# Transformer layer with attention and a mixture of experts: w1 and w3 loaded behind the first inputs and cast mostly ahead of step 0, finer loads and transfers, the last down products by tile

## What was changed

The f32 copies of w1 and w3 get storage of their own (`raw_all`), which later serves `res`, `x1t1` and `ct1`; w1 is loaded right behind the first inputs and w3 behind the first row moves. Their casts move from steps 24 to 31 to steps -6 to 8 (four of the six thirds ahead of step 0), and the subtractions from steps 25 to 32 to steps 7 to 32. The first inputs are issued in another order and in halves over two queues. In the opening of batch 1 the turned products are copied out by ScalarE (`take_opened`) and multiplied by the sine on GpSimd (`turn_second`), VectorE keeping the two cosine products; one near copy goes from ScalarE to VectorE; v of batch 1 comes two steps earlier; five idle matmuls are added at step -5. The gate rows come in four transfers a batch (1, 1, 2 and 4 chunks) where there were two (4, 4) and three (1, 2, 5). The down products of the last three chunks run tile by tile, with a bank of their own for tiles 1 to 3, so that statistics, root and store of the last layer norm go by tile and by half.

```diff
-ITEM_BETWEEN = {2: ("ta", 3), 3: ("tb", 1), 6: ("te", 1), 8: ("ct", 1)}
-ITEM_AFTER = {3: ("tc", 1), 5: ("td", 1), 11: ("y1", 0)}
+ITEM_BETWEEN = {2: [("ta", 3)], 3: [("tb", 1)], 6: [("te", 1)], 8: [("ct", 1)]}
+ITEM_AFTER = {3: [("tc", 1)], 5: [("td", 1)], 11: [("y1", 1), ("y1", 2), ("y1", 3)]}
 
 
 def items_of_chunk(n):
-    return [items[n] for items in (ITEM_BETWEEN, ITEM_AFTER) if n in items]
+    return ITEM_BETWEEN.get(n, []) + ITEM_AFTER.get(n, [])
...
 WEIGHT_AT = {2: [1], 3: [2], 4: [3], 5: [4, 5], 6: [6], 7: [7], 8: [8], 13: [10], 15: [11], 16: [12],
              18: [13, 14, 15, 16, 17]}
 DOWN_AT = {2: [0], 3: [1], 4: [2], 5: [3], 6: [4, 5], 7: [6], 8: [7], 9: [8], 12: [9], 14: [10], 16: [11], 17: [12],
-           18: [13, 14, 15, 16, 17]}
+           18: [13, 14]}
+TAIL = (15, 16, 17)
 LAST_CHUNK = max(*DOWN_AT, *WEIGHT_AT)
 RING = 3
 
@@ -145,21 +146,24 @@
     return sum(not is_shared(k) and (k in WEIGHT_ON_VECTOR) == (m in WEIGHT_ON_VECTOR) for k in range(m))
 
 
-WARM = 14
-CHOSEN_PARTS = [[(0, 4), (4, 8)], [(0, 1), (1, 3), (3, 8)]]
+WARM, WARM_AT = 14, {-5: 5}
+CHOSEN_PARTS = [[(0, 1), (1, 2), (2, 4), (4, 8)], [(0, 1), (1, 2), (2, 4), (4, 8)]]
 S_BUFS, A_BUFS = 3, 6
 
 PIECES = 3
 PIECE = NC1 * P // PIECES
-HIGH_AT = {24: (0, 0), 25: (0, 1), 26: (0, 2), 29: (1, 0), 30: (1, 1), 31: (1, 2)}
-LOW_AT = {25: (0, 0), 26: (0, 1), 27: (0, 2), 30: (1, 0), 31: (1, 1), 32: (1, 2)}
+HIGH_AT = {-6: [(0, 0), (0, 1)], -5: [(0, 2)], -1: [(1, 0)], 3: [(1, 1)], 8: [(1, 2)]}
+LOW_AT = {7: (0, 0), 12: (0, 1), 17: (0, 2), 22: (1, 0), 27: (1, 1), 32: (1, 2)}
 XB_AT = {18: 0, 21: 1}
 
-OPENING_AT = {-9: (0, "v"), -8: (1, "ks"), -7: (1, "q"), -6: (1, "qs"), -5: (1, "k"), -1: (1, "v")}
-ROPE_AT = -5
+OPENING_AT = {-9: (0, "v"), -8: (1, "ks"), -7: (1, "qs"), -6: (1, "q"), -5: (1, "k"), -3: (1, "v")}
+TAKE_AT = {-7: "ks", -6: "qs"}
+TAKEN_NO = {name: n + 1 for n, name in enumerate(TAKE_AT.values())}
+TURN_AT = {-7: "ks", -6: "qs"}
+ROPE_AT = {-6: "q", -5: "k"}
 SPLIT_AT = {-3: (0, 0), -2: (1, 0), -1: (0, 1), 0: (1, 1), 1: (0, 2), 2: (1, 2)}
 ROUND_AT = {-2: (0, 0), -1: (1, 0), 0: (0, 1), 1: (1, 1)}
-COPY_V_AT = 0
+COPY_V_AT = -2
...
         ot2 = sb("ot2", [P, T])
-        ct = [sb(f"ct{b}", [NEXP, T]) for b in range(B)]
-        x1t = [sb(f"x1t{b}", [P, T]) for b in range(B)]
+        raw_all = sb("raw", [P, 2 * NC1 * P])
+        raw = [raw_all[:, n * NC1 * P:(n + 1) * NC1 * P] for n in range(2)]
+        ct = [sb("ct0", [NEXP, T]), raw_all[0:NEXP, 3 * T:4 * T]]
+        x1t = [sb("x1t0", [P, T]), raw_all[:, 2 * T:3 * T]]
         xh = [sb(f"xh{b}", [P, T], F32R) for b in range(B)]
         xl = [sb(f"xl{b}", [P, T], F32R) for b in range(B)]
-        res = [sb(f"res{b}", [P, TT, E]) for b in range(B)]
+        res = [raw_all[:, b * T:b * T + T].rearrange("p (t e) -> p t e", t=TT) for b in range(B)]
...
-        raw = [weighted_all[:, n * NC1 * P:(n + 1) * NC1 * P] for n in range(2)]
...
-            return psO[:, P * t:P * t + P] if b == 0 or t < 2 else ring_bank("y1", 0)[:, P * (t - 2):P * (t - 2) + P]
+            return psO[:, P * t:P * t + P] if b == 0 or t == 0 else ring_bank("y1", t)[:, 0:P]
...
-            sp.dma_start(xt[0][:, :], xt_in[:, 0:T]).then_inc(xt_loaded[0], 16)
-            sp.dma_start(near_table[:, :], near_in).then_inc(near_table_loaded, 16)
+            sp.dma_start(table[:, :], small_in).then_inc(small_loaded, 16)
+            sp.dma_start(xt[0][0:HALF, :], xt_in[0:HALF, 0:T]).then_inc(xt_loaded[0], 16)
+            sp.dma_start(near_table[0:HALF, :], near_in[0:HALF, :]).then_inc(near_table_loaded[0], 16)
             sp.dma_start(cos[:, :], cos_in).then_inc(cos_loaded, 16)
             sp.dma_start(bits[:, :, :].rearrange("p a n -> p (a n)"), bits_in.bitcast(BF16)).then_inc(bits_loaded, 16)
             sp.dma_start(xt[1][:, :], xt_in[:, T:2 * T]).then_inc(xt_loaded[1], 16)
+            sp.dma_start(raw[0], w1_in).then_inc(raw_loaded[0], 16)
...
             move_rows(sp, 0, 0, 2, False)
             set_ones(1)
+            sp.dma_start(raw[1], w3_in).then_inc(raw_loaded[1], 16)
             load_mrows(0)
...
-            sp.wait_ge(rope_ready[0], 2 * B)
-            sp.wait_ge(rope_ready[1], 2 * B)
+            sp.wait_ge(rope_ready[0], 3)
+            sp.wait_ge(rope_ready[1], 3)
+            sp.wait_ge(turned_ready[0], 1)
+            sp.wait_ge(turned_ready[1], 1)
             sp.wait_ge(v_ready, B)
             sp.dma_start(wp[:, :], wproj).then_inc(wp_loaded, 16)
             load_mrows(4)
-            sp.dma_start(raw[0], w1_in).then_inc(raw_loaded[0], 16)
             load_mrows(5)
-            sp.dma_start(raw[1], w3_in).then_inc(raw_loaded[1], 16)
             load_mrows(6)
             sp.dma_start(w2c[:, :], w2_in).then_inc(w2_loaded, 16)
             load_mrows(7)
...
                         if b == 0:
-                            dst = (qs, ks)[part][0][HALF * half:HALF * half + HALF, :, :].rearrange("p a n -> p (a n)")
-                            dst = dst.bitcast(F32).rearrange("p (c n) -> p c n", n=T)
+                            dst = (qs, ks)[first // 4][0][HALF * half:HALF * half + HALF, :, :].rearrange("p a n -> p (a n)")
+                            dst = dst.bitcast(F32).rearrange("p (c n) -> p c n", n=T)[:, first % 4:first % 4 + end - first, :]
                         else:
                             dst = flat[HALF * half:HALF * half + HALF, first:end, :]
                         sp.dma_start(dst, rows.broadcast_to([HALF, end - first, T])).then_inc(chosen_loaded[b][part], 16)
...
-            sp.dma_start(ov[1][:, TT // 2:TT, :], res[1][:, TT // 2:TT, :]).then_inc(out_stored, 16)
-            sp.wait_ge(out_stored, 16 * 3)
+            sp.dma_start(ov[1][:, 3:4, :], res[1][:, 3:4, :]).then_inc(out_stored, 16)
...
+            def turn_second(name):
+                side = names.index(name) // 2
+                pool.wait_ge(taken, TAKEN_NO[name])
+                pool.wait_ge(roped_ready[side], 1)
+                nc.gpsimd.tensor_tensor(rope_sin[:, side, :], opened[:, side, :], sin[:, :], ALU.mult).then_inc(turned_ready[side], 1)
...
+                if s in TURN_AT:
+                    turn_second(TURN_AT[s])
                 if s in SPLIT_AT:
                     split(1, *SPLIT_AT[s])
...
-            root(3, 2)
+            for half in range(2):
+                pool.wait_ge(spread_ready, 4 + half)
+                tiles = slice(2 * half, 2 * half + 2)
+                nc.gpsimd.tensor_tensor(rstd[2][:, tiles], var[:, tiles], minus_half[:, tiles], ALU.pow).then_inc(rstd_ready, 1)
 
         @block.scalar
         def _(act):
-            act.dma_start(table[:, :], small_in).then_inc(small_loaded, 16)
+            act.dma_start(xt[0][HALF:P, :], xt_in[HALF:P, 0:T]).then_inc(xt_loaded[0], 16)
+            act.dma_start(near_table[HALF:P, :], near_in[HALF:P, :]).then_inc(near_table_loaded[1], 16)
             act.dma_start(wqk[:, :], wqk_in).then_inc(wqk_loaded, 16)
+            act.dma_start(chooser[:, :, :, :].rearrange("p n a m -> p (n a m)"), chooser_in.bitcast(BF16)).then_inc(chooser_loaded, 16)
             act.dma_start(sin[:, :], sin_in).then_inc(sin_loaded, 16)
-            act.dma_start(chooser[:, :, :, :].rearrange("p n a m -> p (n a m)"), chooser_in.bitcast(BF16)).then_inc(chooser_loaded, 16)
             act.dma_start(wv[:, :], wv_in).then_inc(wv_loaded, 16)
...
                 nc.scalar.copy(qs[0][:, pair, :], NEAR_BANK[pair][0]).then_inc(near_copied, 1)
-                nc.scalar.activation(ks[0][:, pair, :], NEAR_BANK[pair][1], ACT.Identity, bias=ones_row).then_inc(near_copied, 1)
+                if pair:
+                    nc.scalar.activation(ks[0][:, pair, :], NEAR_BANK[pair][1], ACT.Identity, bias=ones_row).then_inc(near_copied, 1)
...
+            def take_opened(name):
+                act.wait_ge(opening_product, OPENING_NO[1, name])
+                i = names.index(name)
+                nc.scalar.activation(opened[:, i // 2, :], OPENING_BANK[1][name], ACT.Identity,
+                                     bias=bcol[:, i:i + 1]).then_inc(taken, 1)
...
+                if s in TAKE_AT:
+                    take_opened(TAKE_AT[s])
                 take_items(ITEM_AT_STEP.get(s, ()))
                 if ("te", 0) in ITEM_AT_STEP.get(s - 1, ()):
                     exp_logits(0)
-                if s in HIGH_AT:
-                    n, piece = HIGH_AT[s]
+                for n, piece in HIGH_AT.get(s, ()):
...
+            act.wait_ge(res_ready[1], 2)
+            act.dma_start(ov[1][:, 2:3, :], res[1][:, 2:3, :]).then_inc(out_stored, 16)
...
-                    for half in range(2):
-                        last = nc.tensor.matmul(psO[:, 0:2 * P] if half == 0 else bank[:, 0:2 * P], identf[:, :],
-                                                x1[1][:, 2 * half:2 * half + 2, :], start=True, stop=False)
+                    for t in ((0, 1) if n == 1 else (n,)):
```

(113 more changed lines are left out.)

## The computation

```python
x = layernorm(x + attention(x))       # x: (16, 512, 128), f32, 8 cores x 2 batches
x = layernorm(x + experts(x))

def attention(x):                      # 16 heads of 8 channels, causal
    q, k, v = split(x @ Wqkv + bqkv)
    q, k = rope(q), rope(k)            # x * cos + turned(x) * sin
    p = softmax(causal(q @ k.T * 8 ** -0.5))
    return (p @ v) @ Wproj + bproj

def experts(x):                        # 16 experts of 64, 4 chosen in 2 of 4 groups
    c = gate(x)                        # (tokens, 16), 0 where not chosen
    h1, h3 = x @ w1[e], x @ w3[e]      # for each expert e
    y = sum over e of (silu(h1) * h3 * c[:, e]) @ w2[e]
    return y + (silu(x @ ws1) * (x @ ws3)) @ ws2
```

## Where the time went without the edit

| | |
|---|---|
| time, median of 2 runs | 164.53 us (164.49 to 164.58) |
| the profiled execution | 165.58 us, span of its slowest core (core 6) 163.8 us |
| spans of the cores | 158.7 to 163.8 us |
| mean granted TensorE clock | 0.903 to 0.933 of full (core 6: 0.912) |
| TensorE, weight loads | busy 137.4 us (84%), 83.0 us (51%) |
| VectorE, ScalarE, GpSimd | busy 99.1 us (61%), 79.2 us (48%), 77.6 us (47%) |
| DMA | 12.44 MB, mean 76 GB/s |

### One profiled run, no edit

How to read it: one execution, slowest core, us unless ns; L and a number is a source line. 1 busy time by engine, 2 the same in 40 slices (tenths; PEclk the granted TensorE clock), 3 DMA queues, 4 the chain that set the end, 5 groups by cost and what they waited for, 6 DMA issues and landing times.

```text
span 163.8 us, 3147 instructions; the slowest of 8 cores (158.7 to 163.8 us)
## 1 busy us (share of the span) xinstructions
PE 137.4 (84%) x1165; PEld 83.0 (51%) x1165; DVE 99.1 (61%) x205; ACT 79.2 (48%) x154; POOL 77.6 (47%) x130
## 2 busy tenths in 40 slices
PE   6696996487999999999967997993989979998850
PEld 2231633355354454545523423582979867886840
DVE  6079559966798988987960125331483816635631
ACT  0315800359497777889778256721119422262001
POOL 8603823729555446839799113005369060715011
PEclk9998579967799999999996569999699999999998
DMA  4860380100235424040400000099300006990002
GB/s 65 220 220 0 96 208 4 28 24 4 52 88 162 113 104 134 23 147 0 152 0 4 0 4 0 22 232 210 59 0 4 2 10 163 216 200 4 0 0 64
DMA packets 9616, 12.44 MB, mean 76 GB/s; under 512 B 1680, under 2 KB 6224, under 8 KB 9592
## 3 DMA queue, kind: packets, MB, share of 16 engines
q1 hardware_dynamic: 8176, 10.92, 26.4%
q10 hardware_dynamic: 1424, 1.31, 3.0%
HBM read 8.75 MB, written 0.59 MB: 57 GB/s over the span
## 4 chain that ended last, share of the span: by engine, by line
PE 50%; DVE 16%; ACT 13%; issue 11%; DMA 4%; POOL 3%; POOLq 1%; DVEq 0%; ACTq 0%
PE psO L946 11%; ACT probs L712 7%; PE psR L933 7%; PE psO L996 5%; PE psA L896 5%; DMA table<-in_small 4%; PE psR L774 4%; PE psA L903 3%; PE psA L765 2%; PE psA L763 2%; PE psA L764 2%; PE psR L996 2%; PE psR L769 2%; DVE rope_cos L1029 2%; DVE sh L1248 1%
## 5 line engine op out<-in xcount | busy, mean ns | idle before, releaser
L712 ACT ACTIVATE probs<-psR 128x512 f32<-128x512 f32 x80 | 43.0, 604 | 20.4 <-PE psR L933 20.4
L555 POOL TENSOR_SCALAR_AFFINE_SELECT probs<-probs 128x512 f32<-128x512 f32 (+1 forms) x40 | 21.9, 548 | 28.1 <-ACT probs L712 22.8
L946 PE MATMUL psO<-probs,v 128*18 128x512 f32 (+3 forms) x256 | 25.6, 481 | 0.0
L896 PE MATMUL psA<-ks,qs 64*128 64x128 bf16 (+3 forms) x128 | 21.5, 324 | 3.3 <-DVE mx L1063 1.5
L933 PE MATMUL psR<-qs,ks 64*128 64x384 bf16 (+3 forms) x128 | 21.7, 327 | 2.4 <-ACT probs L712 2.0
L733 ACT ACTIVATE silus<-psA 128x512 f32<-128x512 f32 x18 | 10.6, 597 | 25.7 <-PE psA L765 25.7
L1063 DVE TENSOR_REDUCE mx<-psA 128x2 f32<-128x1024 f32 x16 | 19.6, 1225 | 4.2 <-PE psA L903 3.8
L903 PE MATMUL psA<-bits 64*128 64x64 bf16 (+1 forms) x256 | 18.9, 214 | 0.0
L996 PE MATMUL psO<-w2c,a 128*128 128x128 f32 x96 | 13.9, 284 | 5.0 <-POOL a L430 3.9
L933 PEld LDWEIGHTS psR<-qs,ks 64*128 64x128 bf16 x128 | 6.4, 97 | 22.9 <-ACT probs L712 10.1
L903 PEld LDWEIGHTS psA<-bits 64*128 64x128 bf16 x256 | 14.6, 101 | 5.4 <-issue 1.3
(11 more groups left out here) (150 smaller groups left out, 252.0 us busy)
## 6 DMA issues: line engine op xcount, KB each, us to landing
probs<-bounce_c SPq DMA_DIRECT2D x2, 640.0 KB, 8.7
qs<-parts SPq DMA_DIRECT2D x12, 96.0 KB, 2.4
a<-in_w SPq DMA_DIRECT2D x2, 576.0 KB, 4.1
qs<-bounce_c SPq DMA_DIRECT2D x2, 512.0 KB, 6.6
ks<-bounce_c SPq DMA_DIRECT2D x2, 512.0 KB, 9.8
ks<-parts SPq DMA_DIRECT2D x9, 96.0 KB, 2.2
w2c<-in_w SPq DMA_DIRECT2D x1, 576.0 KB, 3.9
xt<-in_xt SPq DMA_DIRECT2D x2, 256.0 KB, 8.0
```

The source lines that it names most:

```text
L555: nc.gpsimd.affine_select(out=at, in_=at, compare_op=ALU.is_ge, fill=0.0, base=0, pattern=pattern, channel_multiplier=-1).then_inc(causal_ ...
L712: nc.scalar.activation(probs[:, j % 2, 2 * u + half, :], ring_bank("b", 2 * s + half)[:, :], ACT.Exp, scale=SCALE).then_inc(ring_freed_act, 1)
L896: nc.tensor.matmul(slot[:, T * half + at:end], qs[b][rows, pair, P * qt:P * qt + P], ks[b][rows, pair, 0:P * qt + P], start=True, stop=False)
L946: last = nc.tensor.matmul(psO[32 * hq:32 * hq + TWO, P * kt:T], v[j // GROUPS][:, kt, 4 * (j % GROUPS) + hq, :], probs[:, j % 2, unit, at: ...
```

## Measured

Run time went down by 6.7%.

The changed kernel takes 154.32 us (median of 11 runs) against 165.57 us before (10 runs), ratio 0.9327, 95% interval 0.9275 to 0.9379: 11.1 us faster by the ratio, where 7.5 us had been forecast. The time lies inside the range.

A forecast was written before the change was run, and what follows sets the result against it. TensorE was taken to bound most of the kernel where the change acts, starved at four places; 3.5 + 1.2 + 2 + 1.2 = 7.9 us, less a little for moved waits, turned 164.5 into 157.0 us, range 152.5 to 161.5.

The forecast's parts named there:

- The experts: Expert down products: TensorE waits 3.9 us for first weighted chunks, longest 2.9; single-chunk transfers of gate rows give back 2 us.
- The middle of attention: 80 to 100 us: moving w1 and w3 casts and spreading subtractions removes about 1 us waiting and most low clock, 3.5 us.
- The step that failed: Middle of attention, 80 to 90 us: w1 and w3 casts and subtractions fill ScalarE and GpSimd, TensorE starves, its clock falls.
- two windows: 80 to 100 us in attention: mean clocks 0.86 and 0.63, costing about 1.4 + 3.7 = 5.1 us against full clock.
- strongest counter-case: Early loads delay inputs and rows 3 to 4 us, ScalarE blocks on w3, one core's clock falls: about 166 us.
- The opening: Batch 1 opening: two of four 0.66 us rotations leave VectorE, near copy beside its twin: 1.5 us, less 0.3 for w1.
- The rival: Early w1 and w3 loads hold first inputs and row transfers back 3 to 4 us on the same queue; no separate chance.
- The end: Kernel end: statistics of 0.95 us and a power showing 1.09 us run mostly under the last products: 1.2 us.

## Afterwards

### Why the prediction was right, and which of its terms were not

The forecast was 157.0 us, faster, and 154.32 us was measured. The main cause of the outcome is one line: the gate rows, which weight the experts' hidden values, come back from DRAM one chunk at a time first instead of four. With that line alone (and the one that places the chunks), the kernel before went to 160.16 us (ratio 0.9623), and with that line alone undone the changed kernel went from 154.32 to 160.49 us. It is about half of the 11.1 us. The three groups of parts close the sum: 5.6 to 6.2 us for these transfers, 3.3 to 4.3 us for all that lies ahead of the experts, and 1.3 us at the end, by its stage in the traces, are 10.2 to 11.8 us.

1. **The experts: right mechanism, term too small.** The prediction took 2 us, as part of TensorE's 3.9 us of waits for the first weighted chunks. The stretch from the first to the last down product fell from 49.5 to 45.3 us, and the fine transfers alone gave 45.4. More of the wait went than was counted: the first weighted product comes 3.5 to 4.3 us after the first transfer's issue in place of 8.0 to 9.2, and TensorE's waits fall from 3.6 to 5.0 us to 1.0 on every core, about 3 us on the median core. And the wait had its price behind it, which the prediction put at nothing: all eight cores had 3.4 or 6.8 us at 1.2 GHz between the first and the last down product before, none has one there in the changed kernel or with the fine transfers alone, and seven of eight have one again with the coarse transfers put back. What is left of the 4.2 us, about 1.2 us, is the estimate for it.

2. **The middle of attention: the mechanism held in part, and the size was luck.** The prediction gave 3.5 us on the slowest core, most of it clock, to moving the casts and subtractions of w1 and w3. On the median core the second pass did shorten by 3.4 us, from 65.8 to 62.4, but with only the casts and subtractions put back late the time was 154.54 us, 0.2 to 0.8 us above the changed kernel. At full clock two groups of steps take 8.67 and 8.27 us with the casts and 8.28 and 7.91 us without: 0.75 us. The step that failed is that a ScalarE (8.22 of 10 us) and a GpSimd (9.22) full of casts were what starved TensorE, so that without them the slowest core would have its clock back. The starved stretch is still there without the casts. Four microseconds of core 3 of the changed kernel, whose clock falls at 80.1 us, and four of core 6, whose clock does not fall (the stretch, its length, busy us of TensorE, weight loads, VectorE, ScalarE and GpSimd, then the granted clock, DMA share and GB/s):

```profile
76.00:80.00 4.00, 2.76 (x29) 1.07 (x21) 1.74 (x5) 3.02 (x7) 3.04 (x8) 1.00 0.01 3
```

```profile
77.00:81.00 4.00, 2.47 (x21) 1.00 (x21) 0.41 (x2) 3.02 (x8) 3.03 (x7) 1.00 0.02 4
```

   What changed is how often the clock falls behind it. The profile of before has 10.2 to 13.7 us at half clock there on all eight cores, the changed kernel 10.2 us on one and 3.4 us on another. Counting the cores with 6.8 us or more there, all eight have it before, seven with the fine transfers alone, seven with all that lies ahead of the experts put back, three with the casts alone put back, two each with the opening, the first loads or the coarse transfers alone put back, and one in the changed kernel. So the casts' place by itself settles little of it. Low mean clocks (0.955 or less) were 72 of 72 core executions before, 11 of 72 after and 15 of 24 with the casts alone put back; but they were 12 of 32 with only the order of the first loads put back, so how much of that rise is the casts' is not settled. The Trainium skill, TensorE: Matmul & The Clock Gate, section "Part 1: The HAM clock gate", says that the monitor behind the clock runs on its own and does not begin anew with a kernel, so that the point of a change varies from run to run. By that rule one core may drop and its neighbour not, in the same program, and the trace agrees: core 3 dropped behind 2.76 busy us in 4, core 6 did not behind 2.47.

3. **The slowest core hides the clock.** The metric is the slowest of eight. In the changed kernel core 3 (low clock) took 64.8 us for the second pass and core 6 (none) 61.2 us. Though only 11 of 72 core executions are low, eight of the nine program executions that they come from have at least one, and in seven of them a low core is the slowest. With the casts put back the mean core lost 2.6 us (149.7 to 152.3) and the slowest only 1.0 (152.3 to 153.3), since it was low already. The prediction counted the clock's return "on the slowest core", the one core that has not got it back: between the slowest core of before and that of after, the second pass shortened by 1.9 us and not by 3.5. It also priced the low clock too high: it took 5.1 us for two windows that hold 10.2 us at half clock, and 10.2 us at half clock cost 3.6 us here (64.8 against 61.2). The part of its strongest counter-case that did come true is this one, a clock that still falls late in attention on one core.

4. **The opening: right mechanism, term too small.** Forecast 1.2 us; step 0 begins 2.7 us earlier on the median core (31.4 to 28.7), 4.9 us earlier on the slowest cores (33.8 to 28.9). With the old opening of batch 1 alone put back (four rotations on VectorE, no idle matmuls) step 0 came 1.4 us later, and the kernel took 0.2 to 1.0 us more. Two rotations of 0.66 us would explain that, but that run also had the clock at half ahead of step 0 on all eight cores, so the share of each is not shown. The rest goes with the clock, by the records: ahead of step 0 or around it the kernel before had at least 6.8 us at half clock on every core (13.7 us on core 6), the changed one 3.4 us on six cores and none on two. The order of the first loads is 0.3 us at step 0 and nothing at the end. The rival, that early w1 and w3 loads would hold back the first inputs and the row moves, did not happen: with both loads early, TensorE's first product began at 6.7 us (median) against 6.2, and step 0 came earlier all the same.

5. **The parts ahead of the experts are worth more together than the single undos show.** Put back one at a time, the casts, the opening of batch 1 and the first loads cost 0.2, 1.0 and 0.0 us by medians; put back together, with the near copy and the loads of w1 and w3 as well, 4.3 us (3.3 by ratios, interval 1.3 to 5.3), with the low clock late in attention on 7 of 8 cores. Either the parts back each other up, or the near copy and the late loads, undone only in that joint run, carry the difference; no run separates the two. The likely link is the clock, which fell on some cores in each single undo and on nearly all with everything back. Why the same starved stretch keeps its clock when it comes a few microseconds earlier is not shown by any run here and stays open.

6. **The end: right.** Forecast 1.2 us; from the last down product to the end 6.2 us became 4.9 (medians). One tile's statistics of 0.31 us stand behind the last product in place of 0.95 us for four, and the last power is 0.69 us over two columns in place of 1.04 over four. No run changed this alone, but two differ in little else: the kernel before with the fine transfers alone (160.16 us, 6.3 us from the last down product) and the changed kernel with all that lies ahead of the experts put back (158.63 us, 4.7 us).

The sum came out 3.6 us short because the experts and the opening were priced by the waits and instructions themselves, without the lower clock that followed them; for the experts the runs show this, for the opening it is read from the records. Between the slowest core of before and that of after (spans 163.8 and 151.9 us) the opening gave 3.7 us more than forecast and the experts 2.5 more, the middle of attention 1.6 less. That the total stayed within the range owes something to these errors partly cancelling.

### What to carry to other kernels

When a consumer waits for the first part of a large transfer, make the first part small: 128 KB in place of 512 KB brought the first product 4 to 5 us forward, counted from its issue, for the price of some more issues on an idle queue. Price a wait of TensorE with the lower clock that follows it, and check that clock on every core: with eight cores the time is that of the unlucky one, so a change that merely makes the drop rarer shows in the mean core long before it shows in the time. And undo parts together as well as singly: here the single undos of the early part explained 1.2 of 3 to 4 us. Let the joint undo hold the very parts that were undone singly, or the difference cannot be put down to their interplay.

### What the runs showed of the hardware

The stretches at half clock were 3.4 to 13.7 us long, in all eight kernels traced, apart from the one that each kernel ends in. One of 10.2 us late in attention cost 3.6 us of time (64.8 against 61.2 us on two cores of one execution). The Trainium skill, TensorE: Matmul & The Clock Gate, section "Terms", reckons the penalty as the time at the lower rate times the share of pulses lost; an estimate by that page is 5.1 us for 10.2 us, and the measured 3.6 us is less; that other engines held part of that stretch is the likely reason, which was not tried. Four microseconds with TensorE busy 2.5 to 2.8 of them came before a fall on one core and passed without one on others, in the same execution.

The time from issue to landing of the gate rows, a broadcast from DRAM to 64 partitions a transfer, in the page of before and then of the changed kernel (KB each, median us):

```profile
qs<-bounce_c SPq DMA_DIRECT2D x2, 512.0 KB, 6.6
```

```profile
qs<-bounce_c SPq DMA_DIRECT2D x4, 128.0 KB, 3.0
```

The same coarse transfers took 5.9 to 8.4 us over the cores in the run with that line undone on the new kernel (8.4 on its slowest), where the eight cores issued the first between 94.1 and 98.6 us; before, they took 6.2 to 7.5 us and the first was issued between 99.9 and 104.1 us. Whether the cores slow each other there was not tried.
